# Cross-attention with a routed FFN: PV quads issued in pairs, a probability ring of eight, the negated-max transposition at full width

### What is the reference?

```python
q, k, v = heads(layernorm(x) @ Wq + bq), heads(ctx @ Wk + bk), heads(ctx @ Wv + bv)
logits = einsum('bhqd,bhkd->bhqk', q, k) * scale + mask * -1e9
x = x + merge(softmax(logits) @ v) @ Wo + bo
h = layernorm(x).reshape(T, 256)
p = softmax(h @ wg); e = argmax(p); gate = p[e]
loc = number of earlier tokens with the same e; token dropped if loc >= T // 8
x = x + gate * (h @ W[e].T + b[e])
```

### What does the change do?

PV quads stand in TensorE's list in adjacent pairs, and `probs` has eight slots instead of four, so ScalarE waits for an older quad. The tile of negated-max parts is flat and zeroed at the start; each transposition reads 128 columns of it and writes all 128 output rows, of which 24 are used as before. The bank assignment and the order of steps of all engines are new; the router, its top expert and the experts' exponential stand one sequence further back (-3 instead of -2).

```diff
--- before.py
+++ after.py
@@ -37,6 +37,7 @@
     XROW = MROW + 3
     KROWS = XROW + 3
     NMP = 3 * HH
+    PROBS = 8
     SCALE = float(DEP) ** -0.5
     ROW = D + 4
     MEAN, RSTD, GATE, TOK = D, D + 1, D + 2, D + 3
@@ -96,9 +97,9 @@
         v_sb = sb("v_sb", [P, RING, TC, H, 32])
         mx = sb("mx", [P, 2, TC, HH])
         nm_rest = sb("nm_rest", [P, 2, TC, HH])
-        nm_cols = sb("nm_cols", [P, 2, TC, 3, HH], BF16)
+        nm_cols = sb("nm_cols", [P, 2, (TC - 1) * NMP + P], BF16)
         nm_rows = sb("nm_rows", [NMP, 2, S], BF16)
-        probs = sb("probs", [P, 4, 2 * S])
+        probs = sb("probs", [P, PROBS, 2 * S])
         av = sb("av", [P, 2, 2, S])
 
         rec = sb("rec", [P, 2, TC, HH])
@@ -174,8 +175,8 @@
         pool_const = sem("pool_const")
         dve_const = sem("dve_const")
 
-        BANK = {"V": 0, "MTb": 2, "C2T": 1, "X2T": 0, "NT": 1, "XT": 0, "L": 2,
-                "O": 1, "MTa": 2, "R": 0, "K": 1, "Q": 2, "C1T": 1}
+        BANK = {"R": 2, "V": 0, "C2T": 1, "MTb": 0, "X2T": 2, "NT": 1, "K": 0,
+                "XT": 2, "L": 0, "O": 1, "MTa": 2, "C1T": 0, "Q": 1}
         TASKS = list(BANK)
         made = {t: sem(f"made_{t}") for t in TASKS}
         high = {t: sem(f"high_{t}") for t in ("XT", "NT")}
@@ -222,8 +223,8 @@
         PARTS = [(0, 0), (0, 1), (1, 0)]
         ROUTE1, ROUTE2 = 7, 6
         ROUTE = ROUTE1 + ROUTE2
-        STAGE = {"V": 0, "MTb": 0, "C2T": -1, "X2T": -2, "NT": -1, "XT": 3, "L": -3,
-                 "O": -1, "MTa": 1, "R": -2, "K": 3, "Q": 3, "C1T": 0}
+        STAGE = {"R": -3, "V": 0, "C2T": -1, "MTb": 0, "X2T": -2, "NT": -1, "K": 3,
+                 "XT": 3, "L": -3, "O": -1, "MTa": 1, "C1T": 0, "Q": 3}
         FIRST, LAST = -3, B - 1 + 3
         FULL = range(4, 13)
         assert len(FULL) % RING == 0
@@ -364,15 +365,15 @@
                         apart(sp)
                         sp.dma_start(out_v[i + st], rows[:, s, :, 0:D]).then_inc(store_out[s], 16)
 
+                relayout("Q", 0)
+                load_c(3)
+                negmax_rows(0, -1)
+                load_residual(0)
                 load_x(3)
-                mask_row(0)
-                negmax_rows(1, -2)
-                relayout("K", 0)
-                relayout("Q", 0)
-                negmax_rows(0, -1)
-                load_residual(-2)
-                load_c(3)
+                negmax_rows(1, -1)
+                relayout("K", 1)
                 store(-3)
+                mask_row(1)
                 if known == -1:
                     sp.dma_start(be_sb[:, :, :], b_exp.rearrange("(o e) d -> o e d", o=1).to_broadcast([P, E, D])).then_inc(we_landed, 16)
                 if known is not None and B - 3 <= known <= B:
@@ -413,7 +414,8 @@
             g.memset(ident[:, :], 0.0).then_inc(pool_const, 1)
             g.memset(ident_b[:, :], 0.0).then_inc(pool_const, 1)
             g.memset(tri[:, :], 1.0).then_inc(pool_const, 1)
-            pool.wait_ge(pool_const, 6)
+            g.memset(nm_cols[:, :, :], 0.0).then_inc(pool_const, 1)
+            pool.wait_ge(pool_const, 7)
             g.affine_select(out=ident[:, :], in_=ident[:, :], compare_op=ALU.not_equal, fill=1.0,
                             base=0, pattern=[[-1, P]], channel_multiplier=1).then_inc(pool_const, 1)
             g.affine_select(out=ident_b[:, :], in_=ident_b[:, :], compare_op=ALU.not_equal, fill=1.0,
@@ -431,19 +433,20 @@
 
                     if has(st, i, known):
                         b, c = i + st, nm_chain[half]
+                        cols = nm_cols[:, half, 0:TC * NMP].rearrange("p (q r h) -> p q r h", q=TC, r=3)
                         pool.wait_ge(max_done, H * b + HH * (half + 1))
                         wait(pool, made["MTb" if half else "MTa"], b)
                         apart(pool)
-                        g.tensor_copy(nm_cols[:, half, :, 0], mx[:, half]).then_inc(c, 1)
+                        g.tensor_copy(cols[:, :, 0], mx[:, half]).then_inc(c, 1)
                         pool.wait_ge(c, 4 * b + 1)
                         apart(pool)
-                        g.tensor_tensor(nm_rest[:, half], mx[:, half], nm_cols[:, half, :, 0], ALU.subtract).then_inc(c, 1)
+                        g.tensor_tensor(nm_rest[:, half], mx[:, half], cols[:, :, 0], ALU.subtract).then_inc(c, 1)
                         pool.wait_ge(c, 4 * b + 2)
                         apart(pool)
-                        g.tensor_copy(nm_cols[:, half, :, 1], nm_rest[:, half]).then_inc(c, 1)
+                        g.tensor_copy(cols[:, :, 1], nm_rest[:, half]).then_inc(c, 1)
                         pool.wait_ge(c, 4 * b + 3)
                         apart(pool)
-                        g.tensor_tensor(nm_cols[:, half, :, 2], nm_rest[:, half], nm_cols[:, half, :, 1], ALU.subtract).then_inc(c, 1)
+                        g.tensor_tensor(cols[:, :, 2], nm_rest[:, half], cols[:, :, 1], ALU.subtract).then_inc(c, 1)
 
                 def context_parts(st):
 
@@ -542,17 +545,17 @@
                                                  ).then_inc(scat_out[s], 16)
 
                 rstd1(3)
+                context_parts(3)
                 low_part("K", 2)
+                residual(-1)
                 rest_part("Q", 2)
-                context_parts(3)
-                residual(-1)
                 low_part("Q", 2)
                 negmax_parts(0, 1)
                 token_and_seen(-3)
                 xnT_low(3)
+                rest_part("K", 3)
                 scatter(-3)
                 rstd2(-1)
-                rest_part("K", 3)
                 negmax_parts(1, 1)
                 if known in (-2, -1):
 
@@ -593,8 +596,8 @@
 
                     if has(0, i, known):
                         act.wait_ge(p2_ready, H * i + (n + 1))
-                        wait(act, pv_done, QUADS * i + (n // 2 - 1))
-                        a.activation(probs[:, n % 4], P2[n % 2][:, :], ACT.Exp, scale=SCALE).then_inc(exp_done, 1)
+                        wait(act, pv_done, QUADS * i + (n // 2 + 1 - PROBS // 2))
+                        a.activation(probs[:, n % PROBS], P2[n % 2][:, :], ACT.Exp, scale=SCALE).then_inc(exp_done, 1)
 
                 def flat(task, dst, signal):
                     a.activation(dst.rearrange("p c t -> p (c t)"), bank_of(task)[:, :], ACT.Copy).then_inc(signal, 1)
@@ -677,22 +680,25 @@
                         wait(act, rows_ready, b)
                         a.activation(le[:, :, :], ld[:, :, :], ACT.Exp).then_inc(le_ready, 1)
 
+                mid_part("K", 2)
                 probabilities(0)
+                projected("Q", 2)
                 probabilities(1)
-                mid_part("K", 2)
                 sums_evac(1, -1)
+                probabilities(2)
+                high_part("Q", 2)
                 values(0)
-                probabilities(2)
                 probabilities(3)
+                probabilities(4)
                 negmax_evac(1, 0)
-                high_part("Q", 2)
-                probabilities(4)
                 probabilities(5)
                 x2T_evac(-2)
+                probabilities(6)
                 anT_high(-1)
-                probabilities(6)
                 probabilities(7)
                 mid_part("Q", 2)
+                expert_exp(-3)
+                projected("K", 3)
                 probabilities(8)
                 probabilities(9)
                 xnT_evac(3)
@@ -703,12 +709,9 @@
                 negmax_evac(0, 1)
                 probabilities(12)
                 probabilities(13)
-                projected("K", 3)
+                high_part("K", 3)
                 probabilities(14)
                 probabilities(15)
-                high_part("K", 3)
-                expert_exp(-2)
-                projected("Q", 3)
                 if known == -2:
                     act.wait_ge(w_landed, 16 * 5)
                     weight_high(WEIGHT["V"])
@@ -881,16 +884,16 @@
                         v.tensor_copy(sloti[:, s], slotf[:, :]).then_inc(rows_ready, 1)
 
                 statistics1(3)
-                normalise2(-2)
-                softmax_rows(0, -1)
+                top_expert(-3)
                 maximum(0)
                 maximum(1)
-                one_hot(-3)
+                normalise2(-2)
                 maximum(2)
                 maximum(3)
                 softmax_rows(1, -1)
                 maximum(4)
                 maximum(5)
+                one_hot(-3)
                 normalise1(3)
                 maximum(6)
                 maximum(7)
@@ -898,14 +901,14 @@
                 maximum(8)
                 maximum(9)
                 location(-3)
-                residual_sum(-1)
                 maximum(10)
                 maximum(11)
-                statistics2(-1)
+                residual_sum(-1)
                 maximum(12)
                 maximum(13)
-                top_expert(-2)
+                statistics2(-1)
                 maximum(14)
+                softmax_rows(0, 0)
                 maximum(15)
```

(38 more changed lines are left out.)

### Where does the old version spend its time?

The page is one execution under the profiler, slowest core; times in us unless marked ns, Lnnn a source line. Parts: engine busy times, 40 slices in busy tenths (PEclk is TensorE's granted clock), DMA queues, the critical chain, the costliest instruction groups (busy, mean ns, idle before and its releaser), DMA issues.

```text
span 468.7 us, 12248 instructions
## 1 busy us (share of the span) xinstructions
PE 406.5 (87%) x3588; PEld 299.8 (64%) x3588; DVE 356.3 (76%) x937; ACT 280.3 (60%) x565; POOL 286.2 (61%) x487
## 2 busy tenths in 40 slices
PE   0568889999999999999999999999999995179940
PEld 0453656777677777768676777677766655168830
DVE  6318757878988898888989878989788755259860
ACT  2441767777877778687868677777777671022200
POOL 3666637565677676777767677677662543407773
PEclk9965989999999999999999999999999997569985
DMA  6577672635344453636362634445362321185221
GB/s 201 171 243 252 224 197 73 174 82 151 103 150 117 140 142 120 173 104 190 88 192 68 183 87 142 116 135 136 116 170 83 115 71 43 29 266 171 98 100 56
DMA packets 59787, 64.10 MB, mean 137 GB/s; under 512 B 6532, under 2 KB 56678, under 8 KB 59619
## 3 DMA queue, kind: packets, MB, share of 16 engines
q1 hardware_dynamic: 54690, 51.01, 38.3%
q0 software_dynamic: 4224, 12.08, 7.0%
q10 hardware_dynamic: 832, 0.53, 0.4%
HBM read 21.59 MB, written 16.93 MB: 82 GB/s over the span
## 4 chain that ended last, share of the span: by engine, by line
PE 76%; DVE 9%; DMA 5%; issue 4%; POOL 3%; ACT 2%; POOLq 0%; DVEq 0%; SPq 0%
PE bank L993 20%; PE bank L1040 15%; PE bank L1010 13%; PE bank L1024 12%; PE bank L984 8%; PE bank L1118 3%; DVE g_y L954 2%; DMA out<-ks,g_tok 2%; DVE ks L960 1%; DMA qs<-nm_rows 1%; POOL out L574 1%; PE bank L1212 1%; PE bank L1051 1%; DVE mx L767 1%; DVE ks L939 1%
## 5 line engine op out<-in xcount | busy, mean ns | idle before, releaser
L767 DVE TENSOR_REDUCE mx<-bank 128x2 f32<-128x512 f32 x256 | 165.7, 685 | 35.0 <-PE bank L1024 32.9
L597 ACT ACTIVATE probs<-bank 128x512 f32<-128x512 f32 x256 | 139.0, 595 | 56.3 <-PE bank L1010 54.6
L1024 PE MATMUL bank<-ks,qs 99*128 99x256 bf16 x512 | 101.3, 281 | 1.1 <-DVE mx L767 1.1
L1010 PE MATMUL bank<-qs,ks 102*128 102x256 bf16 x512 | 98.3, 275 | 1.8 <-DMA qs<-nm_rows 1.7
L1040 PE MATMUL bank<-probs,v_sb 128*32 128x256 f32 x1024 | 82.1, 393 | 0.0
L474 POOL TENSOR_TENSOR qk<-qk,parts 128x512 f32<-128x512 f32 x32 | 37.4, 1170 | 47.4 <-ACT parts L643 42.7
L1010 PEld LDWEIGHTS bank<-qs,ks 102*128 102x128 bf16 x512 | 40.9, 100 | 34.6 <-issue 22.2
L1024 PEld LDWEIGHTS bank<-ks,qs 99*128 99x128 bf16 x512 | 48.6, 99 | 18.2 <-issue 6.0
L574 POOL DMA_INDIRECT out<-ks,g_tok x32 | 32.3, 1008 | 23.3 <-DVE ks L960 14.1
L540 POOL DMA_INDIRECT slots_d<-rows,sloti x32 | 33.0, 1032 | 13.8 <-issue 7.2
L633 ACT ACTIVATE qk<-bank,bias_qk 128x256 f32<-128x256 f32 x64 | 26.9, 471 | 24.3 <-PE bank L993 24.3
(11 more groups left out here) (108 smaller groups left out, 738.7 us busy)
## 6 DMA issues: line engine op xcount, KB each, us to landing
ks<-parts SPq DMA_DIRECT2D x96, 128.0 KB, 2.4
qs<-parts SPq DMA_DIRECT2D x96, 128.0 KB
slots_d<-weT POOLq DMA_DIRECT2D x8, 520.0 KB, 5.4
g_rows<-slots_d SPq DMA_DIRECT2D x8, 520.0 KB, 5.3
x_sb<-in_x SPq DMA_DIRECT2D x16, 256.0 KB, 3.9
c_sb<-in_ctx SPq DMA_DIRECT2D x16, 256.0 KB, 3.6
xr<-in_x SPq DMA_DIRECT2D x16, 256.0 KB, 2.9
out<-rows SPq DMA_DIRECT2D x16, 256.0 KB, 3.7
```

The costliest lines, as they stand in the source:

```text
L597: a.activation(probs[:, n % 4], P2[n % 2][:, :], ACT.Exp, scale=SCALE).then_inc(exp_done, 1)
L767: v.tensor_reduce(mx[:, h // HH, :, h % HH], P1[h % 2][:, :].rearrange("p (q t) -> p q t", q=TC), AX.X, ALU.max, negate=True).then_inc(max ...
L1010: r = t_.matmul(P2[n % 2][:, j * S:(j + 1) * S], ks[0:KROWS, slot, h, c * P:(c + 1) * P], qs[0:KROWS, slot, h, :], start=True, stop=True)
L1024: r = t_.matmul(P1[h % 2][:, q * S:(q + 1) * S], qs[0:XROW, s, h, q * P:(q + 1) * P], ks[0:XROW, s, h, :], start=True, stop=True)
```

### How long did it take before?

| what | value |
|---|---|
| time, median of 3 runs | 469.59 us (469.37 to 470.34) |
| the profiled execution's own time | 470.42 us |
| its span | 468.7 us |
| TensorE matmul busy | 406.5 us (87%) |
| VectorE busy | 356.3 us (76%) |
| ScalarE busy | 280.3 us (60%) |
| GpSimd busy | 286.2 us (61%) |
| chain that ended last, share of TensorE | 76% |
| its costliest lines | L993 20%, L1040 15%, L1010 13%, L1024 12%, L984 8% |

### What did the forecast say?

TensorE was taken to bind the attention rounds; 1.25 us saved a round over some 14.5 rounds gives 18 us at best, 70% of it about 12.5. Predicted 457 us, from 451 to 464.

### Did it help?

Slower: a run takes 2.2% more time than it did.

| | median | runs | ratio to before (95%) |
|---|---|---|---|
| before | 469.96 us | 469.37 to 470.57 (4) | |
| after | 480.23 us | 478.81 to 481.75 (4) | 1.0219 (1.0183 to 1.0255) |

The change makes the kernel slower by 10 us, where I had forecast 457 us. The profiled execution has a span of 478.0 us (before: 468.7).

A forecast was written before the change was run, and what follows sets the result against it.

The forecast's parts named there:

- TensorE binds the rounds, so what shortens its sequence shortens the round: Attention rounds, about 50 to 350 us: TensorE always busy, chain of waits on it alone, a round some 21.2 us.
- its second place: The negated-max transposition's other place in a round: full width should save less there than 0.2 to 0.25 us.
- 1.25 us a round: TensorE's chain: 0.96 us from four pairs of PV quads plus 0.3 from full-width transpositions, on a 21.2 us round.
- 14.5 rounds, of which 70% arrive, 12.5 us: Whole kernel: the round saving over some 14.5 rounds is 18 us at best; 70% taken, about 12.5 us.
- The discount: Only 70% of 18 us arrives: PV blocks of 1.0 us open holes in VectorE's maxima, TensorE sometimes awaits score banks.
- The larger ring and the moved transfers I expect to cost nothing: Larger probability ring, moved transfers and router one round later: no cost, as the number of rounds stays.
- The strongest way to the other side: Paired blocks starve VectorE and ScalarE, score-bank stalls exceed 0.24 us a pair, start and end lengthen: about 474 us; slower 0.08.

### Why was the prediction wrong?

**The main cause.** The change made the kernel slower (480.23 us against 469.96) because it also reordered the list by which SyncE issues transfers. With only that list put back to the old one, the changed kernel took 458.56 us, 21.7 us less and 11 us faster than before. Most of the cost is big loads issued ahead of transfers that TensorE waits for. With the 1 MB load of the experts' bias issued one turn earlier, out of the way of the first query stack, it took 470.06 us. With only the context load (256 KB) put behind the negated-max rows (12 KB, which TensorE needs for its next score products) it took 469.34 us. With both, and the expert weights moved as well, 460.45 us.

**"TensorE binds the rounds, so what shortens its sequence shortens the round": right.** The pair of quads took 1.00 us instead of 1.14 and had one exit of 0.10 instead of two, 0.24 a pair as forecast; the transposition of the negated maxima and what follows it went from 0.80 to 0.56, and at its second place from 1.08 to 0.96. Forecast were 1.25 us a round. With the core of the change alone (pairs, ring of eight, wide transposition) in the old orders a round took 20.7 us instead of 21.9, about 1.2; with the new orders 20.9 when nothing disturbed it. The Trainium skill, "TensorEngine Tiling (Array Packing)", section "Key Properties", says that changing the tiling mode drains TensorE; the trace agrees in so far as each pair saved 0.14 us on the way into the narrow quads and 0.10 on the way out. (The round was misread as 21.2 us: the product of the queries starts at 199.22 and 221.12, not at 199.9 and 221.1. The sum does not hang on it.)

**"14.5 rounds, of which 70% arrive, 12.5 us": right in kind, a little high.** The core alone took 459.63 us, 10.1 less than before. The discount was put down to the wrong thing. VectorE did not starve TensorE: with the core alone TensorE was busy 50.00 of 50 us in the rounds. What was too large is the number of full rounds: from the 5th to the 16th sequence, 11 rounds, the core won 12.3 us (227.5 instead of 239.8), and outside of them it won nothing and lost some 1 us at the start.

**"The larger ring and the moved transfers I expect to cost nothing": this step failed**, and it alone turned the sign. I took the argument that holds for steps off the critical path and applied it to the transfer list without following one transfer. The rows of the negated maxima are transposed by TensorE, copied by ScalarE and moved by a transfer, and TensorE needs them in its next round; that loop had slack, not much. Two changes met in it:

- The new compute orders shorten it. From the transposition of the first half to its use by the first score product were 7.5 us (216.00 to 223.47), now 5.7 (225.84 to 231.52). With the core alone in the old orders they were 7.1.
- The new list lengthens it. The transfer now stands behind the context load too, and the query stack ahead of it starts later, behind a store and the mask row: ready at 181.0, issued at 184.35, landed for use at 187.38.

One round of each kernel between 160 and 225 us, in us from the start of that transposition:

| kernel | rows issued | rows used | between | wait |
|---|---|---|---|---|
| before | 1.1 | 7.5 | 6.3 | none |
| core alone, old orders, old list | 2.4 | 7.1 | 4.8 | none |
| core, old orders, new list | 4.2 | 7.4 | 3.2 | 0.15 |
| new orders, old list | 1.0 | 5.7 | 4.6 | none |
| new orders, new list (after) | 4.1 | 7.2 | 3.0 | 1.34 |
| the same, context load behind the rows | 2.9 | 5.7 | 2.8 | none |

Where TensorE waited, the rows took 3.0 to 3.1 us from issue to landing. With the old orders the new list uses up the slack to the last tenth; with the new orders it is overdrawn. Of the 3.1 us by which the new list delays the issue in the new orders (1.0 to 4.1), 1.3 come back when the context load moves, enough to end the wait; the rest comes from the later start of the query stack.

Either alone costs little: the new list with the old compute orders cost 3.6 us, the new compute orders with the old list nothing measurable, both together 21.7. The start is another case, of landing and not of issuing: the query stack was issued at the same time with and without the bias load ahead of it (30.6 and 30.4 us), but its transfers took 5.9 us to land instead of 2.4 (medians), and the first scores came 5.5 us later. With the old compute orders and the whole new list the stack went out 4 us earlier (26.6 us), and the first scores were only 1.5 us late.

**A stall is dearer than its length.** The round with the 1.34 us wait took 24.0 us instead of 20.9. The other 1.8 us are matmuls at the lower clock: the granted clock was 0.50 in the 2 us behind (188 to 190), and a pair of quads took 1.94 us instead of 1.07. The Trainium skill, "TensorE: Matmul & The Clock Gate", section "Part 1: The HAM clock gate (the "warmup" mystery)", says that the clock is throttled by default and activity releases it; the trace agrees in so far as the granted clock was back at 1.00 from 191 us on, after TensorE had worked without a gap at 0.50.

**"The strongest way to the other side", pairs starving VectorE and the score banks, 474 us, was the wrong one.** TensorE's waits for maxima were 1.9 us in all, from 43 to 55 us, before the full rounds. The true way, the transfer list, stood in the diff, and I gave slower only 0.08.

**What stays open.** Some 2.6 us of what the early bias load won lie in the last rounds and are not traced to it. With the three big loads out of the way the kernel is 1.9 us above the one with the old list (460.45 beside 458.56), and which of the remaining differences of the list that is was not tried; the store and the mask row ahead of the query stack are the likely ones, as they delay it. Whether the expert weights alone matter was not tried either. That the new compute orders are sensitive through the shorter loop is read from the traces above; no run lengthened that loop alone.

### What carries over to other kernels?

An engine that only issues transfers is part of the schedule: when a diff reorders its list, follow each small transfer that the binding engine waits for, from ready to issue to landing, and look for big loads newly ahead of it. A shorter round has less slack for every loop that closes through memory, so a list that was harmless becomes the limit; after shortening the binding engine, list its loops and their slack. A small late transfer can be mended by moving one big load behind it, here 10.9 us for one line. And a transfer can be late without being issued late, when a big one is still landing ahead of it.

### What did the hardware show that I had not expected?

- A wait of 1.34 us in an otherwise gapless stretch was followed by a granted clock of 0.50 and cost 3.1 us in all. So were one of 1.15 us in the same run (0.50 from 144 to 146 us) and those of 1.11 and 1.33 us with the bias load early. But waits of 0.42 and 0.44 us left the clock at 1.00, and so did one of 1.14 us with the new list and the old orders, and in the changed kernel even one of 2.04 us that ended at 79.57 (1.00 from 78 to 84 us). The length of a wait alone does not tell whether the clock falls.
- Two single edits varied more from run to run than the kernel before: 466.44 to 471.36 us (8 runs) with the bias load early and 467.62 to 473.45 us (8 runs) with the context load behind, beside 468.8 to 471.44 us (17 runs) for the kernel before. That fits waits that come and go by a fraction of a microsecond and each bring the clock down or not; it was argued from the traces, not shown.
